# A gated graph network on eight cores: a new beginning by batch, another order of VectorE, and one weight's halves summed by an accumulating DMA

## The diff under test

The x of group 0 is loaded in three pieces, two of batch 0 ahead of adj and one of batch 1 behind it. Group 0 goes through variance, root, normalisation, turning, aggregation and U3 product batch by batch. VectorE writes the normalised x without the maximum with 0; the maximum is taken where it is rounded, split or copied (Relu on ScalarE, `max` on VectorE). ScalarE normalises all of group 1 and rounds it, which VectorE did in part. One half of w3 is loaded straight into `w_sum["w3"]`, and GpSimd issues a DMA that adds the other half to it in memory; the difference moves from GpSimd to VectorE. VectorE's order in the beginning is new, and there is one warm-up matmul less. `centred` is gone; `mean_var`, `var_eps` and `rstd` have a buffer for each group.

```diff
@@ -16,7 +16,7 @@
-WARM_UPS = 14
+WARM_UPS = 13
...
         @block.sync
         def _(sp):
-            for n, part in enumerate((slice(0, 1), slice(1, NCH), slice(NCH, RB))):
-                sp.dma_start(x_in[0][:, part], x[0][:, part]).then_inc(x0_loaded[n], 16)
+            for n in range(NCH):
+                sp.dma_start(x_in[0][:, n], x[0][:, n]).then_inc(x0_loaded[n], 16)
             sp.dma_start(adj_nat[:], adj_t).then_inc(loaded["adj"], 16)
+            sp.dma_start(x_in[0][:, NCH:RB], x[0][:, NCH:RB]).then_inc(x0_loaded[2], 16)
             sp.dma_start(u_nat["u3"][:], weights["u3"]).then_inc(loaded["u3"], 16)
             sp.dma_start(w_nat["w4"][:], weights["w4"]).then_inc(loaded["w4"], 16)
+            sp.dma_start(w_sum["w3"][:], weights["w3"][:, 0:KC]).then_inc(loaded["w3"], 16)
             sp.dma_start(w_nat["w5"][:], weights["w5"]).then_inc(loaded["w5"], 16)
             sp.dma_start(bias_cols[:], bias_cols_in).then_inc(loaded["bias"], 16)
-            sp.dma_start(w_nat["w3"][:], weights["w3"]).then_inc(loaded["w3"], 16)
             sp.dma_start(x_in[1][:], x[1]).then_inc(x1_loaded, 16)
             sp.dma_start(u_nat["u5"][:], weights["u5"]).then_inc(loaded["u5"], 16)
...
+            def inverse_root(q, part, n):
                 pool.wait_ge(var_ready, n)
-                nc.gpsimd.tensor_tensor(rstd[:, part], var_eps[:, part], neg_half[:, part],
+                nc.gpsimd.tensor_tensor(rstd[q][:, part], var_eps[q][:, part], neg_half[:, part],
                                         ALU.pow).then_inc(rstd_ready, 1)
             for b in range(GB):
-                inverse_root(batch(b), b + 1)
+                inverse_root(0, batch(b), b + 1)
             pool.wait_ge(loaded["w3"], 16)
-            nc.gpsimd.tensor_tensor(w_sum["w3"][:], w_nat["w3"][:, 0:KC], w_nat["w3"][:, KC:2 * KC],
-                                    ALU.add).then_inc(w3_summed, 1)
-            pool.wait_ge(w3_summed, 1)
-            pool.wait_ge(w_summed, 1)
-            nc.gpsimd.tensor_tensor(w_diff[:], w_sum["w3"][:], w_sum["w4"][:], ALU.subtract).then_inc(w_diff_ready, 1)
-            pool.wait_ge(first_split, GB)
-            for b in range(GB):
-                pool.wait_ge(normed_ready[0][b], 1)
-            inverse_root(slice(0, RB), GB + 1)
+            pool.dma_start(w_sum["w3"][:], weights["w3"][:, KC:2 * KC], accum_op=ALU.add).then_inc(w_summed["w3"], 16)
+            inverse_root(1, slice(0, RB), GB + 1)
...
@@ -362,11 +349,46 @@
             def turn(q, b):
-                for k in range(KC):
-                    for c in range(NCH):
+                for c in range(NCH):
+                    pe.wait_ge(normed_ready[q][b], c + 1)
+                    for k in range(KC):
                         t = pe.transpose(ps_turned(b)[:, k, c * P:(c + 1) * P],
                                          normed[q][:, b * NCH + c, k * P:(k + 1) * P], ident[:])
                 t.then_inc(turned, 1)
+            def first_aggregate(b):
+                half = slice(b * N, (b + 1) * N)
+                pe.wait_ge(mat_hi_ready, ADJ + 1)
+                for m in range(NCH):
+                    i = b * NCH + m
+                    pe.wait_ge(first_split, i + 1)
+                    for c in range(KC):
+                        cols = slice(c * P, (c + 1) * P)
+                        pe.matmul(ps_a[:, c, half], nat_hi[0][:, i, cols], mat_hi[:, ADJ, m, :],
+                                  start=i == 0, stop=False, skip_group_check=True)
+                        pe.matmul(ps_a[:, c, half], nat_lo[0][:, i, cols], mat_hi[:, ADJ, m, :],
+                                  start=False, stop=False, skip_group_check=True)
+                pe.wait_ge(mat_ready, ADJ + 1)
+                for c in range(KC):
+                    for m in range(NCH):
+                        mm = pe.matmul(ps_a[:, c, half], nat_hi[0][:, b * NCH + m, c * P:(c + 1) * P],
+                                       mat_lo[:, ADJ, m, :], start=False, stop=b == GB - 1 and m == NCH - 1,
+                                       skip_group_check=True)
+                    if b == GB - 1:
+                        mm.then_inc(agg_done, 1)
+            def first_u3(b):
+                half = slice(b * N, (b + 1) * N)
+                pe.wait_ge(hT_split, b + 1)
+                for o in range(KC):
+                    cols = slice(o * P, (o + 1) * P)
+                    for k in range(KC):
+                        triple(ps_r[:, o, half], mat_hi[:, U3, k, cols], mat_lo[:, U3, k, cols],
+                               hT_hi[0][:, k, half], hT_lo[0][:, k, half], b == 0 and k == 0, False)
...
             pe.wait_ge(ident_ready, 1)
-            pe.wait_ge(normed_ready[0][0], 1)
             turn(0, 0)
-            pe.wait_ge(mat_ready, ADJ + 1)
-            pe.wait_ge(first_split, 1)
-            aggregate(0, 0, 0)
-            pe.wait_ge(normed_ready[0][1], 1)
+            first_aggregate(0)
+            pe.wait_ge(mat_ready, U3 + 1)
+            first_u3(0)
             turn(0, 1)
-            aggregate(0, 1, 0)
-            pe.wait_ge(first_split, 2)
-            for c in range(KC):
-                aggregate(0, c, 1).then_inc(agg_done, 1)
-            pe.wait_ge(mat_ready, U3 + 1)
-            pe.wait_ge(hT_split, KC)
-            for o in range(KC):
-                for k in range(KC):
-                    u3_product(0, o, k)
+            first_aggregate(1)
+            first_u3(1)
             pe.wait_ge(mat_ready, W4 + 1)
             r_product(0)
             pe.wait_ge(mat_ready, W5 + 1)
@@ -443,10 +452,8 @@
             for b in range(GB):
-                pe.wait_ge(normed_ready[1][b], 1)
                 turn(1, b)
-            pe.wait_ge(first_split, GB + 1)
+            pe.wait_ge(second_split, 1)
             aggregate_group(1)
...
                 act.wait_ge(source, count)
                 nc.scalar.activation(mat_hi[:, i], mat_source[i][:], ACT.Copy).then_inc(mat_hi_ready, 1)
-            def round_first(b):
-                act.wait_ge(centred_ready, b + 1)
-                act.wait_ge(rstd_ready, b + 1)
-                for i in range(b * NCH, (b + 1) * NCH):
-                    nc.scalar.activation(nat_hi[0][:, i], centred[:, i], ACT.Copy,
-                                         scale=rstd[:, i:i + 1]).then_inc(first_hi_ready, 1)
-                if b == 0:
-                    for i in range(NCH):
-                        last = nc.scalar.activation(normed[0][:, i], centred[:, i], ACT.Copy, scale=rstd[:, i:i + 1])
-                    last.then_inc(normed_ready[0][0], 1)
-            def normalise_second():
+            def round_first(i):
+                act.wait_ge(normed_ready[0][i // NCH], i % NCH + 1)
+                nc.scalar.activation(nat_hi[0][:, i], normed[0][:, i], ACT.Relu).then_inc(first_hi_ready, 1)
+            def normalise_second(i):
                 act.wait_ge(neg_mean_rstd_ready, 1)
                 act.wait_ge(rstd_ready, GB + 1)
-                for i in range(NCH):
-                    last = nc.scalar.activation(normed[1][:, i], x_in[1][:, i], ACT.Relu,
-                                                bias=neg_mean_rstd[:, i:i + 1], scale=rstd[:, i:i + 1])
-                last.then_inc(normed_ready[1][0], 1)
-            def round_turned(q):
+                nc.scalar.activation(normed[1][:, i], x_in[1][:, i], ACT.Identity, bias=neg_mean_rstd[:, i:i + 1],
+                                     scale=rstd[1][:, i:i + 1]).then_inc(normed_ready[1][i // NCH], 1)
+            def round_second():
                 for b in range(GB):
+                    act.wait_ge(normed_ready[1][b], NCH)
+                nc.scalar.activation(nat_hi[1][:], normed[1][:], ACT.Relu).then_inc(second_hi_ready, 1)
+            def round_turned(q, batches):
+                for b in batches:
                     act.wait_ge(turned, GB * q + b + 1)
-                    nc.scalar.activation(turned_batch(hT_hi[q], b), ps_turned(b), ACT.Copy).then_inc(hT_hi_ready, 1)
+                    nc.scalar.activation(turned_batch(hT_hi[q], b), ps_turned(b), ACT.Relu).then_inc(hT_hi_ready, 1)
             def copy_turned(q):
                 for b in range(GB):
                     act.wait_ge(hT_split, GB * q + b + 1)
-                    nc.scalar.activation(turned_batch(hT[q], b), ps_turned(b), ACT.Copy).then_inc(hT_copied, 1)
+                    nc.scalar.activation(turned_batch(hT[q], b), ps_turned(b), ACT.Relu).then_inc(hT_copied, 1)
             def round_a(s):
                 for c in range(KC):
@@ -591,24 +595,29 @@
...
             round_matrix(ADJ, loaded["adj"], 16)
             round_first(0)
             round_first(1)
+            round_turned(0, (0,))
             round_matrix(U3, loaded["u3"], 16)
-            round_turned(0)
+            round_first(2)
+            round_first(3)
+            round_turned(0, (1,))
+            round_matrix(W4, w_summed["w4"], 1)
             round_a(0)
-            round_matrix(W4, w_summed, 1)
```

(160 more changed lines are left out.)

## The program it belongs to

```python
h = jnp.maximum(_layernorm(x, axis=-1), 0.0)      # x: 32 x 256 x 256, float32
h0 = h
for _ in range(3):
    a = jnp.einsum('nm,bmd->bnd', adj, h)         # adj serves as both matrices
    av = jnp.concatenate([a, a], axis=-1)
    z = jax.nn.sigmoid(_lin(av, w3_w, w3_b) + _lin(h, u3_w, u3_b))
    r = jax.nn.sigmoid(_lin(av, w4_w, w4_b) + _lin(h, u3_w, u3_b))
    hv = jnp.tanh(_lin(av, w5_w, w5_b) + _lin(r * h, u5_w, u5_b))
    h = (1.0 - z) * h + z * hv
return x + h
```

## Baseline

| what | us |
|---|---|
| time, median of 3 runs (lowest, highest) | 123.92 (123.91, 124.52) |
| the profiled execution's own time | 124.33 |
| its span, first to last instruction, on core 3, the slowest | 122.7 |
| spans of the other cores | 119.1 to 121.1 |
| TensorE busy on core 3 | 112.7 (92%) |
| VectorE busy | 83.0 (68%) |
| ScalarE busy | 60.1 (49%) |
| GpSimd busy | 9.9 (8%) |

### Profiler output for the unedited kernel

The page is one execution under the profiler, slowest core; times in us unless marked ns, Lnnn a source line. Parts: engine busy times, 40 slices in busy tenths (PEclk is TensorE's granted clock), DMA queues, the critical chain, the costliest instruction groups (busy, mean ns, idle before and its releaser), DMA issues.

```text
span 122.7 us, 1915 instructions; the slowest of 8 cores (119.1 to 122.7 us)
## 1 busy us (share of the span) xinstructions
PE 112.7 (92%) x570; PEld 95.7 (78%) x570; DVE 83.0 (68%) x155; ACT 60.1 (49%) x99; POOL 9.9 (8%) x18
## 2 busy tenths in 40 slices
PE   4932999999999999999999999999999999999970
PEld 3722998888998888898888988778978889888960
DVE  0358658999699842978906988429789069847672
ACT  3009446486755637236647166372366371266050
POOL 4032350120000000000000000000000000000530
PEclk9995579999999999999999999999999999999999
DMA  2599800000002520022510025400215100253404
GB/s 68 153 311 286 281 13 3 0 0 3 5 0 85 180 77 0 5 85 80 140 36 0 3 85 151 110 0 0 85 71 144 41 0 8 88 150 107 167 14 166
DMA packets 9516, 9.83 MB, mean 80 GB/s; under 512 B 1185, under 2 KB 7073, under 8 KB 9506
## 3 DMA queue, kind: packets, MB, share of 16 engines
q1 hardware_dynamic: 9074, 9.45, 24.4%
q10 hardware_dynamic: 432, 0.26, 0.7%
HBM read 6.04 MB, written 3.67 MB: 79 GB/s over the span
## 4 chain that ended last, share of the span: by engine, by line
PE 86%; DMA 4%; DVE 2%; issue 2%; ACT 2%; SPq 1%; DVEq 0%; ACTq 0%
PE ps_r L328 14%; PE ps_r L327 14%; PE ps_r L329 14%; PE ps_h L329 8%; PE ps_h L328 8%; PE ps_h L327 8%; PE ps_a L328 5%; PE ps_a L327 5%; PE ps_a L329 5%; DMA x_in<-dram_x 4%; PE ps_t L367 2%; PE ps_t L486 1%; ACT normed L514 1%; DVE y_out L873 1%; SPq L243 1%
## 5 line engine op out<-in xcount | busy, mean ns | idle before, releaser
L327 PE MATMUL ps_r<-a_hi,mat_hi 128*128 128x512 f32 x48 | 19.0, 397 | 0.0
L328 PE MATMUL ps_r<-a_lo,mat_hi 128*128 128x512 f32 x48 | 19.0, 396 | 0.0
L329 PE MATMUL ps_r<-a_hi,mat_lo 128*128 128x512 f32 x48 | 19.0, 396 | 0.0
L542 ACT ACTIVATE a_hi<-ps_a 128x512 fp32r<-128x512 f32 x12 | 7.2, 599 | 17.7 <-PE ps_a L329 17.6
L762 DVE TENSOR_TENSOR nat_lo<-moved,nat_hi 128x512 fp32r<-128x512 f32 x8 | 5.2, 689 | 15.7 <-ACT nat_hi L584 15.7
L327 PE MATMUL ps_a<-mat_hi,nat_hi 128*128 128x256 f32 x48 | 14.6, 304 | 0.0
L329 PE MATMUL ps_a<-mat_hi,nat_lo 128*128 128x256 f32 x48 | 14.2, 295 | 0.0
L328 PE MATMUL ps_a<-mat_lo,nat_hi 128*128 128x256 f32 x48 | 14.2, 295 | 0.0
L564 ACT ACTIVATE z<-ps_r,bias_z 128x512 f32<-128x512 f32 x12 | 8.3, 688 | 11.9 <-PE ps_r L329 11.9
L550 ACT ACTIVATE r<-ps_r,bias_r 128x512 f32<-128x512 f32 x12 | 8.2, 688 | 8.5 <-PE ps_r L329 6.8
L711 DVE TENSOR_TENSOR a_lo<-ps_a,a_hi 128x512 fp32r<-128x512 f32 x12 | 8.3, 689 | 3.7 <-ACT a_hi L542 3.5
(11 more groups left out here) (111 smaller groups left out, 238.8 us busy)
## 6 DMA issues: line engine op xcount, KB each, us to landing
bounce<-blocks SPq DMA_DIRECT2D x10, 256.0 KB, 2.1
moved<-bounce SPq DMA_DIRECT2D x38, 64.0 KB, 2.1
w_nat<-dram_w SPq DMA_DIRECT2D x3, 512.0 KB, 8.9
u_nat<-dram_u SPq DMA_DIRECT2D x2, 256.0 KB, 8.3
x_in<-dram_x SPq DMA_DIRECT2D x1, 512.0 KB, 9.9
dram_out<-y_out SPq DMA_DIRECT2D x1, 512.0 KB, 4.7
dram_out<-y_out SPq DMA_DIRECT2D x3, 128.0 KB, 1.8
x_in<-dram_x SPq DMA_DIRECT2D x2, 128.0 KB, 2.7
```

Of the source, the lines that this page charges most:

```text
L327: pe.matmul(dst, st_hi, mv_hi, start=first, stop=False, skip_group_check=True)
L328: pe.matmul(dst, st_hi, mv_lo, start=False, stop=False, skip_group_check=True)
L329: return pe.matmul(dst, st_lo, mv_hi, start=False, stop=last, skip_group_check=True)
L542: nc.scalar.activation(a_hi[:, c, :], ps_a[:, c, :], ACT.Copy).then_inc(a_hi_ready, 1)
```

## Expected

The prediction took the bound as when TensorE's products become dense on core 3, plus fixed work. A 3.0 us earlier beginning less 1.1 us of stalls gave 1.9 us gained: 122.0 us, range 120.2 to 124.3.

## Measured

The edit saved 0.95% of the run time.

The changed kernel takes 122.82 us (median), the kernel before 123.80 beside it: a ratio of 0.9905, with a 95% interval of 0.9881 to 0.9929. It is faster by 0.95%, 1.2 us. Ratios, spans and counts of cores leave out runs that took over 1.5% more than the fastest of their kernel or had one die over 1% longer than the other at a lower clock, while the medians of time are of all runs.

The account below looks back on a forecast made before the run.

Parts of the forecast that it names:

- The bound: Whole kernel, slowest core 3: time is the moment TensorE's stream of products becomes dense, plus fixed work.
- batch 0 would be ready near 7 us: VectorE's start: without waiting for batch 1, batch 0's variance, root and normalisation finish near 7 us, as warm-up ends.
- the loads of U3 and then of w5 gate the W4 products: Beginning: U3's load, then w5's, gate TensorE's early work; last U3 products end near 17.4 us, against 20.44 before.
- the 14.0 of the forecast: Load stream in the beginning: w5 should land near 14.0 us.
- the 16.0 of the forecast: VectorE's queue in the beginning: two sums and the split, 0.7 us each, should end near 16.0 us.
- not 3.0: Beginning: last twelve U3 products end near 17.4 us against 20.44 before, 3.0 us gained.
- 1.1 us are given back: Second group: stalls of 0.5 us before its U3 products and 0.6 us at its r products.
- the 1.9 us forecast: Whole kernel: net gain, 3.0 us from the earlier beginning less 1.1 us of second-group stalls.
- The way to slower: TensorE's beginning: gaps between batches' products halve the clock to about 20 us, giving 125.6 us; slower by over 0.5%: 0.15.
- the 3.6 named: U3 and r products: about 3.6 us more than planned if the clock stays halved to about 20 us.

## Review

### Why the prediction came out nearly right, and where it missed

**The main cause.** The change gains by its slowest cores alone. The median span of the slowest core fell from 122.3 to 121.1 us, while cores that kept the full clock went from 119.0 to 120.0 on average. Two things together make the gain: work of batch 0 that no longer waits for the second batch's x, and the clock of TensorE, which that work keeps from falling for long.

That the early work is needed is shown in the changed kernel: with adj loaded behind the second batch's x again the ratio to the kernel before is 1.0032, with the wait for that x put back 1.0147, in place of 0.9905. That it is not enough without the clock is shown in the kernel before: the early start alone, put into it, gives 0.9992, with 10 of 80 cores under a mean clock of 0.975; with ten idle matmuls besides, which hold the clock, it gives 0.9899, with no core under 0.975.

What is open is the clock without the early start. A longer warm-up alone gives 0.9977, not clear of one, but the slowest core of six of nine runs still had a mean clock of only 0.980 to 0.986; in the three others it took 120.7 to 121.5 us, about as long as in the changed kernel (121.1). A clock held on every core of the kernel before was not run, so it is not shown that this would gain less.

The accumulating DMA is not the source: with GpSimd's sum in its place the ratio is 0.9931. That the held clock is a part of the gain in the changed kernel itself follows from its cores (under 0.975 were none of the 120 cores of 15 runs and 4 of the 160 of all 20, and 109 of 400 in the kernel before) and from the kernel before; idle matmuls added to the changed kernel gave 0.9858, with an interval that overlaps its own.

**The bound** was named rightly: the time is the moment of the first W4 product on the slowest core, and fixed work behind it. On core 3 that product moved from 20.44 to 18.68 us, and 102.3 us followed in both kernels. On core 7 of the profiled run after, where it came at 20.32, 102.4 followed.

**That batch 0 would be ready near 7 us** was right on core 3: it was normalised from 7.12 and its transposes began at 7.68, before 11.59. The reason given, the wait for the second batch's x, is not the whole of it: in the kernel before ScalarE's rounding of adj, whose load came only at 9.22 on that core, stood ahead of the rounding and normalising too. So the gain hangs on an early adj. On core 7 of the profiled run after, adj was rounded at 9.50, TensorE waited 3.02 us for the split of batch 0, and the core took 122.7 us, as long as the slowest of the kernel before.

**That the loads of U3 and then of w5 gate the W4 products, so that they begin at 17.4 us,** is the step that failed: no load gated them. On core 3 w5 had landed by 13.7, near the 14.0 of the forecast, and VectorE came to both sums without a wait. What held TensorE was first the order of VectorE's queue: U3 was rounded from 9.00, but its rest came at 11.34, behind the second batch's statistics, and TensorE waited 1.89 us for it. From there on TensorE itself was the limit. It had no pause from 12.28 to 18.68, at a clock of 0.74 and 0.58 of full from 12.5 to 17.5 us, and so took 6.4 us for work that took core 2 5.65 us at the full clock, 0.47 of them a wait. VectorE's last split was done at 16.40, near the 16.0 of the forecast; TensorE came to the products behind it at 17.20. That moving w5's sum behind the split gained nothing (0.9939) agrees. The W4 products thus began 1.3 us later than forecast, and 1.8 us were gained, not 3.0. That core 2 came to 17.46 is luck: it waited for VectorE and for no load.

**That 1.1 us are given back** in stalls of the second group's U3 and r products did not come true: TensorE had no wait on core 3 behind 19 us, and the same 102.3 us followed. This error and the one above have opposite signs and nearly cancel, so that the 1.9 us forecast lie close to the 1.7 of core 3 (122.7 to 121.0) is luck. By the medians of the slowest core the gain is 1.2 us (122.3 to 121.1), as the profiled run before was longer than its median.

**The way to slower**, a clock that falls in the gaps between the batches and stays at half to about 20 us, is in part there: 56 of the 120 cores of 15 of its 20 runs have a mean clock of 0.975 to 0.99, and 120.7 us where the others have 120.0. It cost them 0.7 us and not the 3.6 named; on core 3 the clock was full again from 17.5 us. In four of the other five runs one core fell to 0.952 to 0.972 and took 122.6 to 124.1 us; no trace of these was kept. The Trainium skill ("TensorE: Matmul & The Clock Gate", section "What's actually happening") says that the throttled state is the default and activity releases it. The traces agree: on core 3 of the kernel before the clock was 0.50 from 10 to 15 us, behind 4.28 us without work, and with the early start and ten idle matmuls it was 1.00 on core 7 over the same time.

### What to carry to other kernels

On eight cores the slowest one counts, and it may be slow for another reason than the one whose trace looks typical: compare spans and clocks of all cores over many runs before sizing a change. An early start of a fed engine is worth only what the next in-order queue lets through; follow that queue entry by entry, since an item placed ahead of a wait or behind it decides more than the load it waits for. A beginning that no longer waits for one load leans on another: here the long runs that were traced are those in which adj landed late, so look at the slowest runs too and not only at the median. Where TensorE must wait in the beginning, real or idle work in the gap is part of the gain.

### What the runs showed of the hardware that was not expected

An addition on GpSimd beside one on VectorE holds VectorE up. With w3's halves added by GpSimd, on core 1, the tile `w_sum` (duration in ns min/median/max, first and last start):

```profile
L707 DVE TENSOR_TENSOR w_sum<-w_nat x2: 679/1230/1782, 13.9 to 15.6; 128x512 f32<-128x512 f32 x2
L301 POOL TENSOR_TENSOR w_sum<-w_nat x1: 1522/1522/1522, 13.6 to 13.6; 128x512 f32<-128x512 f32 x1
```

Of two equal sums on VectorE the one that met GpSimd's took 1.78 us and the other 0.68. The same happened on cores 2 and 6 (1.78 and 1.76 us); on the five others both sums of VectorE took 0.68 or 0.69 us. The Trainium skill ("SBUF — State Buffer", section "Who interferes with whom") says that a VectorE instruction with two inputs in SBUF contends with a GpSimd instruction that reads SBUF, and that the later one blocks; this trace agrees, as GpSimd began at 13.58 there and VectorE's first sum at 13.87. With the accumulating DMA both sums of VectorE took 0.68 or 0.69 us on every core: GpSimd only issues it (1.04 us on core 3), and it landed 4.7 us after its issue there.

The same transfers land at quite different times on different cores: the second batch's x took 2.8 to 5.3 us from issue to landing in the kernel before. Cores where it landed late began late: on core 3 it took 5.3 us and the first W4 product came at 20.44, on core 2 it took 2.9 us and that product came at 16.59. In the changed kernel adj took 3.7 to 4.6 us on seven cores and 7.5 on core 7.

How long TensorE sat idle did not decide alone whether its clock fell. In the kernel before it waited 3.11 us for its first transposes on core 1 and the clock stayed at 1.00; it waited 1.89 us on core 4, and the clock was 0.53 from 10 to 12.5 us.
